# External attention with group norm: x loads eleven tiles ahead, scaled x in its own buffer, logits' shift for two batches at once, Wq loaded later

**Trace summary.** The page is one execution under the profiler, slowest core; times in us unless marked ns, Lnnn a source line. Parts: engine busy times, 40 slices in busy tenths (PEclk is TensorE's granted clock), DMA queues, the critical chain, the costliest instruction groups (busy, mean ns, idle before and its releaser), DMA issues.

```text
span 1520.6 us, 27318 instructions
## 1 busy us (share of the span) xinstructions
PE 1455.3 (96%) x9619; PEld 1233.8 (81%) x9619; DVE 1239.7 (82%) x2276; ACT 1033.5 (68%) x1665; POOL 1275.3 (84%) x726
## 2 busy tenths in 40 slices
PE   6899999999999999999998999999999999999996
PEld 6677777778777787777677999999888888888895
DVE  5678888888888888888776888888888878888785
ACT  4678877888778887788664666666555555555564
POOL 0469999989999899999866999998888888888895
PEclk9999999999999999999999999999999999999998
DMA  9656666666666666665587999999999999999996
GB/s 345 222 208 226 224 216 229 219 225 221 218 231 218 227 216 222 228 219 205 191 286 248 367 423 423 422 422 423 423 423 423 423 423 423 423 423 421 424 424 276
DMA packets 98278, 473.38 MB, mean 311 GB/s; under 512 B 10320, under 2 KB 16992, under 8 KB 48992
## 3 DMA queue, kind: packets, MB, share of 16 engines
q1 hardware_dynamic: 98144, 471.65, 79.6%
HBM read 303.83 MB, written 167.77 MB: 310 GB/s over the span
## 4 chain that ended last, share of the span: by engine, by line
PE 62%; SPq 24%; DMA 7%; DVE 2%; issue 1%; POOL 1%; ACT 1%; POOLq 0%; DVEq 0%; ACTq 0%
PE ps L585 14%; PE ps L554 14%; PE ps L592 12%; SPq L385 9%; SPq L390 8%; SPq L395 6%; DMA out_dram<-ring 5%; PE ps L618 4%; PE ps L610 4%; PE ps L711 2%; PE ps L699 2%; DMA ring<-in_x_dram 1%; PE ps L721 1%; PE ps L723 1%; PE ps L722 1%
## 5 line engine op out<-in xcount | busy, mean ns | idle before, releaser
L480 POOL TENSOR_TENSOR stage<-ring,r_bc 128x1024 f32<-128x1024 f32 x128 | 307.0, 2398 | 84.5 <-DMA ring<-in_x_dram 48.8
L1029 DVE BATCH_NORM_STATS2 bnst<-ring 128x6 f32<-128x512 f32 x512 | 316.2, 680 | 52.9 <-ACT ring L796 52.4
L488 POOL TENSOR_TENSOR stage<-stage,T_bc 128x1024 f32<-128x1024 f32 x128 | 306.5, 2395 | 12.6 <-ACT T_bc L872 1.7
L448 POOL TENSOR_TENSOR x_hl<-ring,x_hl 128x1024 fp32r<-128x1024 f32 x123 | 292.6, 2379 | 27.2 <-ACT x_hl L851 27.2
L1136 DVE TENSOR_TENSOR ring<-ps,ring 128x1024 f32<-128x1024 f32 x256 | 300.6, 1215 | 3.5 <-ACT ps L893 1.4
L893 ACT ACTIVATE ps<-ps 128x512 f32<-128x512 f32 x256 | 149.0, 582 | 196.6 <-DVE ps L1130 196.4
L796 ACT ACTIVATE ring<-ps 128x1024 f32<-128x1024 f32 x256 | 248.2, 1021 | 49.7 <-PE ps L554 48.1
L1130 DVE TENSOR_TENSOR ps<-ps,stage 128x512 f32<-128x512 f32 x256 | 177.2, 697 | 116.0 <-POOL stage L488 62.7
L554 PE MATMUL ps<-ident,stage 128*128 128x128 f32 x2048 | 249.7, 276 | 11.2 <-DMA stage<-in_x_dram 8.9
L592 PE MATMUL ps<-x_hl,A_hl 128*128 128x512 f32 x768 | 249.4, 460 | 3.8 <-POOL A_hl L463 3.8
L887 ACT ACTIVATE stage<-ps,Tcol,rstd 128x512 f32<-128x512 f32 x256 | 188.4, 782 | 85.8 <-PE ps L723 85.7
(11 more groups left out here) (140 smaller groups left out, 2652.0 us busy)
## 6 DMA issues: line engine op xcount, KB each, us to landing
stage<-in_x_dram SPq DMA_DIRECT2D x128, 1024.0 KB, 5.0
ring<-in_x_dram SPq DMA_DIRECT2D x128, 1024.0 KB, 21.7
out_dram<-ring SPq DMA_DIRECT2D x128, 1024.0 KB, 21.7
attn_spill<-attn SPq DMA_DIRECT2D x117, 256.0 KB, 2.2
attn<-attn_spill SPq DMA_DIRECT2D x108, 256.0 KB, 20.4
stage<-attn_spill SPq DMA_DIRECT2D x20, 256.0 KB, 20.4
attn_spill<-stage SPq DMA_DIRECT2D x11, 256.0 KB, 4.0
ring<-in_L_conv_Wq_dram SPq DMA_DIRECT2D x1, 1024.0 KB, 8.4
```

The costliest lines, as they stand in the source:

```text
L448: pool.tensor_tensor(x_hl[:, n % 3, 1, :, :].rearrange("p c n -> p (c n)"), ring[:, n % X_SLOTS, (CH - XSPLIT) * ST:CH * ST], x_hl[:, n % ...
L480: pool.tensor_tensor(xr[:, i % 2, :, :], xt, r_bc[:, b % 2, :].unsqueeze(1).to_broadcast([P, 4, CC]), ALU.mult).then_inc(xr_scaled, 1)
L488: pool.tensor_tensor(xr[:, i % 2, :, :], xr[:, i % 2, :, :], T_bc[:, b % 2, :].unsqueeze(1).to_broadcast([P, 4, CC]), ALU.add).then_inc(xr ...
L1029: ins = dve.bn_stats(bnst[:, s // SB % 2, c, s % SB, :], ring[:, s % X_SLOTS, c * ST:(c + 1) * ST])
```

**Timings so far.**

| what | value |
|---|---|
| time, median of 3 | 1521.47 us (1520.11 to 1521.82) |
| span of the profiled execution | 1520.6 us |
| TensorE busy | 1455.3 us (96%) |
| VectorE busy | 1239.7 us (82%) |
| ScalarE busy | 1033.5 us (68%) |
| GpSimd busy | 1275.3 us (84%) |
| moved by DMA | 473.38 MB, mean 311 GB/s |
| DMA rate in each fortieth of the span, 25th to 39th | 421 to 424 GB/s |
| start of the second half's first tile (L699) | 817.51 us |
| load of x into `ring`, store: median from issue to landing | 21.7 us each |

**Task.**

```python
xn = group_norm(x, 32 groups)                  # x: (16, 64, 64, 512), float32
q = xn @ Wq.T + bq
attn = softmax(q @ Mk.T over the 4096 positions of a batch)   # 128 columns
attn = attn / (1e-9 + attn.sum(over the 128 columns))
out = attn @ Mv.T + bv
out = (out - mean) * rsqrt(var + 1e-5) * gamma + beta   # mean and var over batches and positions
return x + leaky_relu(out + xn, 0.2)
```

**Patch.** The x load behind store g is that of tile g + 11 instead of g + 8; it waits for the store of tile g - 1 (before: g - 4), which had the same slot. `xr` gets a buffer of its own; four of the attention's slots move from `attn2` to where `xr` was in `stage`. The factor `r_bc` of batch 0 is spread and copied while the first half ends, and the first two scalings of x stand ahead of the batch norm's setup in GpSimd's program. The shift of the logits is computed for two batches at once, at every second batch, with two columns for each matmul. Wq is loaded behind the x tile 7, not ahead of tile 2, and the weight's matmuls stand in steps 8 and 9, not 5 to 8. The last tile is stored in two halves.

```diff
--- before.py
+++ after.py
@@ -30,11 +30,11 @@
 ATTN_SLOTS = 3
 X_SLOTS = 12
 
-A2_MAIN = 18
-A2_SLOTS = A2_MAIN + 4
+A2_MAIN = 14
+A2_SLOTS = A2_MAIN + 8
 HL_SLOTS = 4
 EARLY = 6
-X2_AHEAD = 8
+X2_AHEAD = 11
 GROUP = 1
 
 LATE_ATTN = 11
@@ -144,10 +144,10 @@
 
         r_bc = sb("r_bc", [P, 2, CC])
         T_bc = sb("T_bc", [P, 2, CC])
+        xr = sb("xr", [P, 2, 4, CC])
 
         xs = stage[:, :, :].rearrange("p s (j c) -> p s j c", j=4)
         zs = stage[:, 0, :].rearrange("p (s c n) -> p s c n", s=2, c=CM)
-        xr = stage[:, 1, :].rearrange("p (s t c) -> p s t c", s=2, t=4)
 
         attn_late = stage[:, :, :].rearrange("p s n -> p (s n)")[:, 0:LATE_ATTN * 4 * (K + 1)]\
             .rearrange("p (n t k) -> p n t k", n=LATE_ATTN, t=4)
@@ -166,7 +166,7 @@
         var_p = ps[:, 6, 3 * K:3 * K + CH]
         misc = ps[:, 7, :]
         gmean_p, gvar_p, dev_p, sq_p = (misc[:, 8 * i:8 * i + CH] for i in range(4))
-        lshift_p = misc[:, 32:33]
+        lshift_p = misc[:, 32:34]
         mean_p = misc[:, 40:40 + CH]
 
 
@@ -248,6 +248,7 @@
         x2_loaded = [sem(f"x2_loaded{i}") for i in range(X_SLOTS)]
         y_stored = [sem(f"y_stored{i}") for i in range(X_SLOTS)]
         attn2_loaded = [sem(f"attn2_loaded{i}") for i in range(A2_SLOTS)]
+        half_stored = sem("half_stored")
         attnT_ready = sem("attnT_ready")
         attnT_hi_ready = sem("attnT_hi_ready")
         attnT_lo_ready = sem("attnT_lo_ready")
@@ -313,13 +314,13 @@
 
             return (attn_ready, n + 1) if late(n) is None else (attn_ready_act, late(n) + 1)
 
-        def T_p(b):
+        def spread_p(b):
 
             return misc[:, CC:2 * CC] if b == 0 else aux_b[:, CC:2 * CC]
 
         def attn2_slot(n):
             q = n % A2_SLOTS
-            return attn2[:, q, :] if q < A2_MAIN else stage[:, 2, (q - A2_MAIN) * 4 * K:(q - A2_MAIN + 1) * 4 * K]
+            return attn2[:, q, :] if q < A2_MAIN else stage[:, 1 + (q - A2_MAIN) // 4, (q - A2_MAIN) % 4 * 4 * K:((q - A2_MAIN) % 4 + 1) * 4 * K]
 
         def loads(sem_list, n):
 
@@ -335,8 +336,6 @@
                 sp.dma_start(vecs[CH * n:CH * n + CH, :], v.rearrange("(c p) -> c p", p=P)).then_inc(vecs_loaded, 16)
             sp.dma_start(MvS0, Mv.rearrange("(c p) k -> p c k", p=P)).then_inc(mv_loaded, 16)
             for i in range(1, STAGE):
-                if i == 2:
-                    sp.dma_start(WqS, Wq.rearrange("(d p) c -> p d c", p=P)).then_inc(wq_loaded, 16)
                 sp.dma_start(stage[:, i, :], x_st[i]).then_inc(x_loaded[i], 16)
 
             for s in range(STEPS):
@@ -359,6 +358,9 @@
                 if n < NS:
                     sp.wait_ge(xt_ready, 2 * (n - STAGE + 1))
                     sp.dma_start(stage[:, n % STAGE, :], x_st[n]).then_inc(x_loaded[n % STAGE], 16)
+                if n == SB - 1:
+
+                    sp.dma_start(WqS, Wq.rearrange("(d p) c -> p d c", p=P)).then_inc(wq_loaded, 16)
                 n = tile_at(s, LAG_LOGITS)
                 if n is not None and n >= NS - X_SLOTS:
                     sp.wait_ge(logits_ready, n + 1)
@@ -380,6 +382,13 @@
 
                 for i in range(g, g + GROUP):
                     q = i % X_SLOTS
+                    if i == NS - 1:
+
+                        sp.wait_ge(y_ready[0], NS)
+                        sp.dma_start(y_st[i][:, 0:2 * C], ring[:, q, 0:2 * C]).then_inc(half_stored, 16)
+                        sp.wait_ge(y_ready[1], NS)
+                        sp.dma_start(y_st[i][:, 2 * C:4 * C], ring[:, q, 2 * C:4 * C]).then_inc(y_stored[q], 16)
+                        continue
                     for h in range(2):
                         sp.wait_ge(y_ready[h], i + 1)
                     sp.dma_start(y_st[i], ring[:, q, :]).then_inc(y_stored[q], 16)
@@ -393,6 +402,7 @@
                         q = n % A2_SLOTS
                         sp.wait_ge(attnT_ready, n - A2_SLOTS + 1)
                         sp.dma_start(attn2_slot(n), attn_dram[n]).then_inc(attn2_loaded[q], 16)
+            sp.wait_ge(half_stored, 16)
             for q in range(X_SLOTS):
                 sp.wait_ge(y_stored[q], 16 * ((NS - q + X_SLOTS - 1) // X_SLOTS))
 
@@ -488,10 +498,8 @@
                 pool.tensor_tensor(xr[:, i % 2, :, :], xr[:, i % 2, :, :],
                                    T_bc[:, b % 2, :].unsqueeze(1).to_broadcast([P, 4, CC]), ALU.add).then_inc(xr_ready, 1)
 
-
-            pool.wait_ge(late_spilled, 16 * LATE_ATTN)
-            pool.wait_ge(gram_done, NS)
             scale_x(0)
+            scale_x(1)
             pool.wait_ge(var_b_ready, 1)
             pool.tensor_tensor(guess[:, :], var_b[:, :], half_neg[:, :], ALU.pow).then_inc(bn_guess, 1)
 
@@ -499,7 +507,6 @@
             pool.wait_ge(bn_s_ready, 1)
             pool.tensor_tensor(MvT2[:, :, :], MvC[:, CM:CH, :], bn_s[:, CM:CH].unsqueeze(2).to_broadcast([P, CM, K]),
                                ALU.mult).then_inc(MvT2_ready, 1)
-            scale_x(1)
             add_constant(0)
             add_constant(1)
             for i in range(2, NS):
@@ -539,8 +546,9 @@
             for s in range(STEPS):
                 if s == 3:
                     setup1()
-                if 5 <= s < 5 + CH:
-                    setup2(s - 5)
+                if SB <= s < SB + 2:
+                    setup2(2 * (s - SB))
+                    setup2(2 * (s - SB) + 1)
                 if s == 10:
                     pe.wait_ge(setup_sbuf, 5)
 
@@ -558,15 +566,16 @@
                 b = batch_at(s, 1)
                 if b is not None:
                     pe.wait_ge(chan_ready, b + 1)
-                    if b >= 1:
-                        pe.wait_ge(lbias_ready, b)
+                    if b >= 2:
+                        pe.wait_ge(lbias_ready, b // 2)
                     pe.matmul(gmean_p, gavg[:, :], chan[:, :, 0], start=True, stop=True).then_inc(gmean_ready, 1)
 
                 b = batch_at(s, 3)
-                if b is not None:
+                if b is not None and b % 2:
+
                     pe.wait_ge(shift_ready, b + 1)
                     for c in range(CH):
-                        mm = pe.matmul(lshift_p, AT[:, c, :], shift[:, b, c:c + 1], start=(c == 0), stop=(c == CH - 1))
+                        mm = pe.matmul(lshift_p, AT[:, c, :], shift[:, b - 1:b + 1, c], start=(c == 0), stop=(c == CH - 1))
                     mm.then_inc(lshift_ready, 1)
 
                 n = tile_at(s, LAG_LOGITS)
@@ -598,6 +607,15 @@
                     pe.wait_ge(spread_ready, b + 1)
                     pe.matmul(gvar_p, gavg[:, :], spread[:, :], start=True, stop=True).then_inc(gvar_ready, 1)
 
+                if s == NS + LAG_LOGITS:
+
+                    pe.wait_ge(rstd_ready, B)
+                    pe.wait_ge(lbias_ready, B // 2)
+                    for c in range(CM):
+                        mm = pe.transpose(spread_p(0)[:, c * P:(c + 1) * P], rstd[:, 0, CM + c:CM + c + 1].to_broadcast([P, P]),
+                                          ident[:, :])
+                    mm.then_inc(r_psum, 1)
+
                 n = tile_at(s, LAG_TURN)
                 if n is not None:
                     pe.wait_ge(probs_ready, n + 1)
@@ -640,7 +658,7 @@
                 pe.wait_ge(MvS_ready, b + 1)
 
                 if b == 0:
-                    pe.wait_ge(r_bc_ready, 1)
+                    pe.wait_ge(*attn_done(NS - 1))
                 else:
                     pe.wait_ge(T_bc_ready, b)
                 for c in range(CM):
@@ -649,13 +667,9 @@
 
             def spread_scale(b):
 
-                if b == 0:
-                    pe.wait_ge(rstd_ready, B)
-                    pe.wait_ge(*attn_done(NS - 1))
-                else:
-                    pe.wait_ge(Wc_lo_ready, b + 1)
+                pe.wait_ge(Wc_lo_ready, b + 1)
                 for c in range(CM):
-                    mm = pe.transpose(aux_b[:, CC + c * P:CC + (c + 1) * P], rstd[:, b, CM + c:CM + c + 1].to_broadcast([P, P]),
+                    mm = pe.transpose(spread_p(b)[:, c * P:(c + 1) * P], rstd[:, b, CM + c:CM + c + 1].to_broadcast([P, P]),
                                       ident[:, :])
                 mm.then_inc(r_psum, 1)
 
@@ -665,7 +679,7 @@
                     pe.wait_ge(bn_self, 8)
                 pe.wait_ge(r_bc_ready, b + 1)
                 for c in range(CM):
-                    mm = pe.transpose(T_p(b)[:, c * P:(c + 1) * P], Tcol[:, b, CM + c:CM + c + 1].to_broadcast([P, P]),
+                    mm = pe.transpose(spread_p(b)[:, c * P:(c + 1) * P], Tcol[:, b, CM + c:CM + c + 1].to_broadcast([P, P]),
                                       ident[:, :])
                 mm.then_inc(T_psum, 1)
 
@@ -725,7 +739,6 @@
 
 
 
-            spread_scale(0)
             turn_attn(0)
             pe.wait_ge(gram_scaled, 1)
             pe.matmul(turn_b, gram, MvT[:, :], start=True, stop=True).then_inc(out_ready, 1)
@@ -844,6 +857,12 @@
```

(22 more changed lines are left out.)

**Outcome.** Change in run time: +1.9%.

The changed kernel takes 1555.24 us (median of 4 runs, 1534.59 to 1555.97) against 1521.64 us before: a ratio of 1.019 (95% interval 1.014 to 1.024), so it is slower. Beside the experiments the kernel before ran 13 times, 12 of them in 1518.49 to 1525.29 us; one slow execution, of 8391.93 us, stands apart. The profiled execution has a span of 1552.8 us, against 1520.6.

A forecast was written before the change was run, and what follows sets the result against it. The prediction took TensorE to bound the first half and the DMA queue, at 423 GB/s, the second. It summed 1521.5 - 18 (ends) - 7 (shift matmuls) - 1.5 (Wq) - 3 (setup) = 1492 us, range 1483 to 1507 us.

The forecast's parts named there:

- the other side: Second half: in-order queue waits for a store issued one step before; 0.5 us per step adds 58 us; slower 0.08.
- The ends: Second half's start and end: earlier load of tile 12 and eleven stores behind the last load win 18 us.
- Half of the shift matmuls: First half, bound by TensorE: shift matmuls cost 15.2 us in all, and half of them go, 7 us.
- Wq later: First half's start: Wq behind the first x tiles frees a 2.5 us transfer; weight matmuls return later; 1.5 us won.
- The setup: Between the halves: both scalings of x move ahead into GpSimd's idle time, 3.5 us less perhaps 0.5.

**Why the prediction was wrong.**

**The main cause.** The queue, SyncE's, now waits before each x load for a store that it issued one step before, and a transfer has landed only when the last of 16 DMA engines has done its part. Only 5.57 us of transfers are queued behind that store. The landings of a transfer's 16 parts drift apart; once they are over 3.5 us apart, the engine that is ahead has only some 2 us of work left when the next load is issued, and the rate falls from 423 to 380 GB/s for the last 540 us. With that wait alone added to the kernel before (old lead of 8 tiles, nothing else changed) it took 1563.8 us against 1521.9. With the lead alone put back to 8 tiles, the changed kernel took 1513.3 us. That the wait costs through the drift is shown by its course: with the same wait the rate was 422 GB/s from 860 to 900 us, at a spread of 2.6 us, and when the queue was made to stand empty for a moment, which set the spread back, it was 422 from 1090 to 1200 us, at 2.5.

**The sum.** From 1000 to 1540 us the mean rate is 379 GB/s, which costs 540 x (1 - 379/423) = 56 us. The span before, 1520.6, less the 9.9 us by which the second half starts earlier, less the gain at its two ends, plus 56, must be 1552.8; so the ends won about 14 us.

**The step that failed** is the one that dismissed the other side: the prediction named this very wait, priced it at 1550 us, and called it unlikely, as one step's transfers, 2.36 MB, would still be queued when that store lands. That is true of the last engine only. At about 1108 us in the changed kernel the first engine had its part of the awaited store landed at 1104.5 us, the last at 1108.3; the first had done 3.8 us of the 5.57 us that were queued, and the next load was issued only at 1108.34:

```profile
1102.80 0.33 SPq L399 DMA_DIRECT2D ring<-in_x_dram  x1
...
1108.34 0.33 SPq L399 DMA_DIRECT2D ring<-in_x_dram  x1
```

The prediction took the 16 engines for one. That its price for this case, 0.5 us in each of 116 steps, 58 us, is near the 56 us measured is luck: steps lost next to nothing until about 980 us, and then some 0.65 us each (2.36 MB at 379 instead of 423 GB/s) in 87 steps. The Trainium skill says in DMA: Bandwidth & Descriptors, section "Why a DMA increments its semaphore by 16 and not by 1", that the engines finish independently and that only the full count of 16 means the data has landed; the spreads of 2 to 15 us in the trace of the kernel before agree. A lead of 10 tiles, with 11.1 us behind the store, bore a spread up to 8.7 us almost without loss (416 GB/s), lost more at 9.7 (357), and took 1517.1 us; a lead of 9, with 16.7 us, kept the full rate until 1400 us and took 1509.9, the lowest median here (its runs overlap those of the lead of 8, at 1513.3).

**The ends.** The gain by an earlier load of tile 12 and more stores behind the last load was put at 18 us; about 14 came, by the sum above. The rates of the two ends say the same. These are the first 82.5 us of the second half and the last 60 us of the span, before and changed (last number: GB/s):

```profile
817.50:900.00 82.50, 82.49 (x630) 78.33 (x631) 71.96 (x85) 52.57 (x87) 74.04 (x32) 1.00 0.85 335
1460.60:1520.60 60.00, 45.92 (x347) 43.08 (x345) 41.84 (x48) 28.93 (x46) 42.34 (x18) 0.91 0.79 330
```

```profile
807.60:890.10 82.50, 82.47 (x630) 78.29 (x631) 71.97 (x85) 52.48 (x87) 75.13 (x32) 1.00 0.96 385
1492.80:1552.80 60.00, 33.85 (x253) 31.03 (x251) 30.15 (x35) 20.71 (x33) 30.95 (x13) 0.85 0.95 369
```

Reckoned at 423 GB/s, the unused time falls from 17.2 to 7.4 us at the start and from 13.2 to 7.7 us at the end, 15 us in all. With the lead put back to 8 tiles the same stretches had 352 and 331 GB/s, 13.8 and 13.0 us unused; so the lead itself won some 12 us of its 18, and the rest of the change 3. The changed kernel's last 60 us still hold some of the slow stretch, so these 12 us are rather too few.

**The first half and the setup.** Half of the shift matmuls was put at 7 us; their busy time fell from 15.2 to 7.6 us. Wq later was put at 1.5 us. The first weight loads of step 13 and of step 127, before and changed:

```profile
58.77 1.90 PEld L554 LDWEIGHTS ps<-ident,stage 128*128 128x128 f32 x16
727.67 1.77 PEld L554 LDWEIGHTS ps<-ident,stage 128*128 128x128 f32 x16
```

```profile
55.61 1.90 PEld L562 LDWEIGHTS ps<-ident,stage 128*128 128x128 f32 x16
721.04 1.77 PEld L562 LDWEIGHTS ps<-ident,stage 128*128 128x128 f32 x16
```

At step 12 the changed kernel was 1.8 us ahead (50.6 instead of 52.4 us), at step 13 3.2 us, and at step 127 6.6, against 8.5 forecast. So Wq gave more than its 1.5 us, and of the 7 us for the shift matmuls only some 3.5 came after step 13. The setup was put at 3 us: the guess no longer stands behind a scaling, and bn_o takes 0.15 us instead of 2.30, as forecast for these two. From var_b's end to the second half's first tile it is 6.9 us instead of 11.9, 5.0 us less; but var_b itself comes only 4.9 us earlier, some 1.8 less than step 127. Where these were lost was not looked at. In all the second half starts 9.9 us earlier, where 11.5 were forecast. In the kernel before, bn_o and the scaling beside it ended together, at 812.21 and 812.20 us (the scaling's row stands here):

```profile
809.67 2.53 POOL L480 TENSOR_TENSOR stage<-ring,r_bc 128x1024 f32<-128x1024 f32 x1
```

That bn_o had waited for GpSimd fits the Trainium skill, SBUF — State Buffer, section "Who interferes with whom", on the port pair that the two share: a VectorE instruction with two SBUF inputs contends with a GpSimd instruction that reads SBUF. The trace agrees in that the 2.15 us are gone with the scaling beside it.

**What stays open.** If the engines ahead only waited for the last one, the rate would be that of the last, about 2% less than full, as an estimate: in the kernel before it lost 15 us on the first in some 600 us. That is near what the lead of 10 tiles cost from 1200 to 1400 us (416 GB/s). With one step queued, and with two after 1400 us, the loss is 10% and more, and 8 KB packets take 341 to 357 ns on average instead of 310, because 9% of them take 685 ns; their median stays 309. The part that landed last needed 3.8 us for its share of a 1 MB load (1108.3 to 1112.1 us) that had been issued at 1102.8, instead of 2.5. That the engines ahead run dry is not shown: the first engine's part of the last store queued landed at 1110.8 us, 2.5 us after the next load was issued, and the DMA share stays at 1.00, where it fell to 0.03 while a forced wait kept the engines empty. Why packets take longer once an engine has less than some 2.5 us of work left was not settled; nor what makes the engines drift. The changed kernel's runs differ by 21 us (one of four took 1534.59), those before by 7 (1518.49 to 1525.29 in 12 runs), which would fit a drift that is not the same each time; that was only argued.

**What to carry to other kernels.**

In a stretch bound by DMA, count what is queued behind a wait in the queue's own order from the first of the 16 landings, not from the last. Leave behind each awaited transfer as much queued work as the 16 landings of one transfer are apart at the end of the stretch, plus some 2.5 us; the margin is read from three leads of this one kernel. Here three steps, 16.7 us, were almost enough, and one, 5.6 us, was not. A longer lead of the loads is not a deeper queue: with as many slots, each tile of lead is taken from the time a store has to land.

**What the runs showed of the hardware.**

The 16 parts of one transfer, taken from one queue in order, landed 1.9 us apart at 880 us and 15.1 us apart at 1440 us in the kernel before, though the queue moved 423 GB/s all the time and a packet of 8 KB took 310 ns on average; at 1437 us the last part alone came 8 us behind the one before it. Behind a wait that left 5.57 us queued the rate fell to 380 GB/s though nearly 16 packets were always under way: 9% of the 8 KB packets took 685 ns on average, the others 311. The DMA share said 1.00 to 1.02 at 423 GB/s and 1.00 at 380, so the rate shows such a loss and the share does not.
